# Joining the scan's output to the image group by group inside the scan, instead of in a pass after it

**Profiler page.** The page is one execution under the profiler, slowest core; times in us unless marked ns, Lnnn a source line. Parts: engine busy times, 40 slices in busy tenths (PEclk is TensorE's granted clock), DMA queues, the critical chain, the costliest instruction groups (busy, mean ns, idle before and its releaser), DMA issues. The chain is left out here.

```text
span 7624.5 us, 170062 instructions
## 1 busy us (share of the span) xinstructions
PE 6196.3 (81%) x69312; PEld 2682.1 (35%) x69312; DVE 6836.9 (90%) x6229; ACT 5237.0 (69%) x5318; POOL 3433.4 (45%) x1801
## 2 busy tenths in 40 slices
PE   6899999999999999898678888888888888753330
PEld 3333333333333333465233333333333333331210
DVE  7799999999999999899699999999999999865655
ACT  3388888888888888533588888888888888620000
POOL 2000000000000000000389999999999999746556
PEclk9999999999999999999899999999999999975655
DMA  2200000000000000000200000000000000122222
GB/s 42 58 8 8 11 8 8 8 8 11 8 8 8 8 11 5 6 7 7 70 8 6 6 6 6 6 6 6 6 6 6 6 6 6 33 81 68 61 59 70
DMA packets 130880, 146.51 MB, mean 19 GB/s; under 512 B 52524, under 2 KB 111692, under 8 KB 129244
## 3 DMA queue, kind: packets, MB, share of 16 engines
q1 hardware_dynamic: 104160, 82.28, 4.1%
q0 software_dynamic: 24576, 50.36, 2.6%
q10 hardware_dynamic: 1440, 3.75, 0.3%
HBM read 98.55 MB, written 37.75 MB: 18 GB/s over the span
## 5 line engine op out<-in xcount | busy, mean ns | idle before, releaser
L1790 POOL TENSOR_TENSOR k_image<-k_image,s_b 128x1024 f32<-128x1024 f32 x1152 | 2700.7, 2355 | 118.3 <-ACT k_image L1703 83.7
L710 ACT ACTIVATE att_prob<-att_scores,a_bound,a_temp 128x1024 f32<-128x1024 f32 x2048 | 2354.4, 1201 | 422.8 <-PE att_scores L653 422.8
L721 DVE TENSOR_TENSOR att_prob_lo<-att_prob 128x1024 f16<-128x1024 f32 x2048 | 2428.5, 1236 | 139.4 <-ACT att_prob L710 122.9
L638 POOL TENSOR_TENSOR k_image<-k_image,att_rden 48x512 f32 x32 | 67.8, 2118 | 2989.4 <-DVE att_rden L733 2989.4
L1703 ACT COPY k_image<-h_du 128x1024 f32<-128x1024 f32 x1152 | 1166.1, 1012 | 323.1 <-PE h_du L1637 322.5
L1753 DVE TENSOR_TENSOR_SCAN h_state_odd<-h_keep,k_image 128x1024 f32<-128x1024 f32 x576 | 1320.0, 2326 | 0.0
L653 PE MATMUL att_scores<-att_queries,att_keys 32*128 32x512 f16 (+1 forms) x20480 | 1294.1, 377 | 21.3 <-DMA att_queries<-qk_halves 18.6
L1709 ACT ACTIVATE h_keep<-h_keep,h_decay 128x1024 f32<-128x1024 f32 x1152 | 1256.7, 1091 | 75.1 <-PE h_keep L1626 51.5
L670 PE MATMUL att_sums<-att_prob,a_values 128*64 128x512 bf16 x8192 | 1125.1, 395 | 0.0
L1626 PE MATMUL h_keep<-h_rows,h_spread 128*128 128x512 bf16 x2304 | 699.3, 385 | 510.4 <-DVE h_state_odd L1753 262.8
L1637 PE MATMUL h_du<-h_rows,h_spread 128*128 128x512 bf16 x2304 | 701.6, 386 | 35.6 <-DMA h_rows<-parts 33.1
(11 more groups left out here) (295 smaller groups left out, 6699.4 us busy)
## 6 DMA issues: line engine op xcount, KB each, us to landing
y_rows<-h_y_sb SPq DMA_DIRECT2D x1024, 3.0 KB
att_queries<-qk_halves SPq DMA_DIRECT2D x124, 128.0 KB, 2.3
parts<-t_part SPq DMA_DIRECT2D x48, 192.0 KB, 2.5
h_rows<-parts SPq DMA_DIRECT2D x128, 72.0 KB
b_shared<-cells,b_index POOLq DMA_INDIRECT x512
qk_halves<-qkv_hi SPq DMA_DIRECT2D x128, 48.0 KB, 1.6
cells<-b_shared SPq DMA_DIRECT2D x4, 1536.0 KB, 5.1
att_keys<-qk_halves SPq DMA_DIRECT2D x32, 128.0 KB, 2.6
```

Source lines behind the costliest of these rows:

```text
L710: nc.scalar.activation(prob[:, u % RING, :], scores[:, u % SLOTS_S, :], ACT.Exp, bias=bound[:, 0:1], scale=temp[:, 0:1]).then_inc(prob_rea ...
L721: nc.vector.tensor_tensor(prob_lo[:, u % RING, :], prob[:, u % RING, :], prob_hi[:, u % RING, :], ALU.subtract).then_inc(low_ready, 1)
L1790: nc.gpsimd.tensor_tensor(drive[k % 3], du_sb[k % 3], b[:, c * CH:(c + 1) * CH], ALU.mult).then_inc(drive_ready, 1)
```

**Old kernel.**

| what | before |
|---|---|
| median of three executions | 7625.82 us (7624.57 to 7626.71) |
| the profiled execution | 7626.92 us, span 7624.5 us |
| busy in the span | VectorE 90%, TensorE 81%, ScalarE 69%, GpSimd 45% |
| VectorE in 6300 to 6600 us (end of the scan) | busy all 300 us |
| VectorE `bn_stats` in the joining block | 32 of 690 ns, 22.0 us |
| GpSimd additions of absolute weights (L1933) | 412 ns each, eight of them |
| VectorE diagonal (L1763) in the scan | 534 ns each, 16 in a group |
| DMA, 6634 to 6642 us / 6658 to 6666 us | 152 GB/s / 199 GB/s |

**Reference program.**

```python
x = x + _L0_conv_ref(_gn(x), ...)      # attention
x = x + _L1_conv_ref(_gn(x), ...)      # patch filter
x = x + _L2_conv_ref(_gn(x), ...)      # the scan, below
x = x + _L3_conv_ref(_gn(x), ...)      # box filter: two 3x3 convolutions, an integral image, gathers

# _L2: D = 192, L = 4096; delta, Bm, Cm come from the tokens by matrix products
A = -jnp.exp(A_log)
def step(h, inp):
    d_l, u_l, B_l, C_l = inp
    dA = jnp.exp(d_l[:, :, None] * A[None])
    h = dA * h + (d_l * u_l)[:, :, None] * B_l[:, None, :]
    y = jnp.einsum('bdn,bn->bd', h, C_l)
    return (h, y)
_, ys = jax.lax.scan(step, h0, xs)
y = ys.transpose(1, 2, 0) + D_param[None, :, None] * u.transpose(0, 2, 1)
y = y * jax.nn.sigmoid(1.0)
# y, read in memory order as [4096 tokens, 192], is folded back to 48 x 128 x 128
# (a token is a 2 x 2 window of 48 channels) and added to the layer's input
```

**Modification.** In every group but the first, TensorE joins the group before in two halves, one at slot 6 of chunk 2 and one at slot 0 of chunk 3: for each of two places it accumulates in PSUM (a free part of the bank of `picked`) y, the skip term and the kept image, three f32 matmuls with the identity, 128 columns each. ScalarE copies each half to a strip beside the image, and SyncE stores the result to `joined_image` in DRAM. The `select` of slot 6 in chunk 2 moves to slot 7. When the last recurrence is done the image is loaded from `joined_image`, while the last group is joined straight into it, and VectorE takes 16 of the 32 `bn_stats`. The block after the scan keeps the other 16, the clearing (one half of the large clear goes from GpSimd to ScalarE) and the preparing of weights; the additions of the skip term, the transposes and the additions to the image are gone from it. `stats` is now the buffer that the program shares among the layers.

```diff
 ROWS_G = GD * 2 * 3
 HALF_K = P // 2
+JOIN_CHUNK = 2
+JOINS = ((JOIN_CHUNK, 6), (JOIN_CHUNK + 1, 0))
+EARLY_COUNTS = 16
...
         drive, du_sb = room[SLOTS:SLOTS + 3], room[SLOTS + 3:SLOTS + 6]
         masked = [room[SLOTS + 6][:, k * 2 * UNIT:(k + 1) * 2 * UNIT] for k in range(2)]
+        beyond = image[:, (1 + H) * W:ROWS * W]
+        y_in = beyond[:, 0:2 * D].rearrange("p (k f) -> p k f", f=D)
+        kept_px, result = beyond[LO, 2 * D:2 * D + BLK], beyond[HI, 2 * D:2 * D + BLK]
+        y_v, skip_v = (t.rearrange("d l -> (d l)").rearrange("(k p f) -> p k f", p=P, f=D) for t in (y_rows, skip_rows))
+        by_place = lambda t: t.rearrange("c (y a x b) -> c a b y x", a=WIN, b=WIN, x=NT)
         spread_f = state_odd[0:ROWS_G, 0:2 * SLOTS * P // CH + 1, :].rearrange("p s t -> p (s t)")[:, 0:2 * SLOTS * P]
         keep = n.ps("keep", [P, 2, CH])
         du = n.ps("du", [P, CH])
         y = n.ps("y", [P, BLK])
...
         loaded, decayed, negated = n.sem("loaded"), n.sem("decayed"), n.sem("negated")
+        join_loaded, joined, result_copied, result_stored, counted = (n.sem(name) for name in (
+            "join_loaded", "joined", "result_copied", "result_stored", "counted"))
         y_stored = [n.sem("y_stored0"), n.sem("y_stored1")]
         rows_loaded = [n.sem("rows_loaded0"), n.sem("rows_loaded1")]
...
@@ -1593,6 +1605,22 @@
                     sp.dma_start(dst, y_sb[32 * q:32 * q + 4, half, :].rearrange(
                         "b (f t) -> b f t", t=TB)).then_inc(y_stored[half], 16)
 
+            def load_join(g):
+                for stored in y_stored:
+                    sp.wait_ge(stored, (g + 1) * (64 * NCH))
+                    sp.nop(nofuse=True)
+                wait_past(sp, joined, g * 2)
+                sp.nop(nofuse=True)
+                for dst, src in ((y_in[:, 0, :], y_v[:, ds(g, 1), :].rearrange("p k f -> p (k f)")),
+                                 (y_in[:, 1, :], skip_v[:, ds(g, 1), :].rearrange("p k f -> p (k f)")),
+                                 (kept_px, kept_image[:, ds(g * BLK, BLK)])):
+                    sp.dma_start(dst, src).then_inc(join_loaded, 16)
+
+            def store_result(g):
+                sp.wait_ge(result_copied, g * 2 + 2)
+                sp.nop(nofuse=True)
+                sp.dma_start(joined_image[:, ds(g * BLK, BLK)], result).then_inc(result_stored, 16)
...
                             store(g - 1, NCH + c - 2, half)
+                    if c == JOIN_CHUNK and not first:
+                        load_join(g - 1)
+                    if c == JOIN_CHUNK + 1 and not first:
+                        store_result(g - 1)
             load(0, 0)
...
                     store(NG - 1, c, half)
-            for stored in y_stored:
-                sp.wait_ge(stored, NG * NCH * 64)
+            load_join(NG - 1)
+            sp.wait_ge(selected, NG * NCH * UNITS_Y // 2)
+            px = slice((NG - 2) * BLK, (NG - 1) * BLK)
+            sp.wait_ge(result_stored, 16 * (NG - 1))
+            sp.dma_start(image[HI, W + px.start:W + px.stop], joined_image[:, px]).then_inc(returned[4], 16)
...
 
+            def join(g, a, copies):
+
+                pe.wait_ge(join_loaded, g * 48 + 48)
+                pe.wait_ge(y_copied, copies)
+                wait_past(pe, result_copied, g * 2 + a)
+                for b in range(WIN):
+                    for k in range(2):
+                        nc.tensor.matmul(placed[:, b, :], y_in[:, k, :].rearrange("p (c q) -> p q c", q=4)[:, 2 * a + b],
+                                         ident[:, :], start=k == 0, stop=False)
+                    last = nc.tensor.matmul(placed[:, b, :].rearrange("c (y x) -> c y x", x=NT), ident[LO, LO],
+                                            by_place(kept_px)[:, a, b], start=False, stop=True)
...
             def slot_steps(g, c, k, first=False):
 
+                if (c, k) in JOINS and not first and g < NG:
+                    a = JOINS.index((c, k))
+                    join(g - 1, a, (g * NCH + JOIN_CHUNK - 1) * 2 + 1 + a)
                 if not (first and c == 0):
                     gy, cy = (g, c - 1) if c else (g - 1, NCH - 1)
-                    if k % 2 == 0 and k >= 2:
+                    late = JOINS[0][1] if c == JOIN_CHUNK and not first else None
+                    if k % 2 == 0 and k >= 2 and k != late:
+                        if (c, k) == (JOIN_CHUNK + 1, 2) and not first:
+                            pe.wait_ge(result_copied, g * 2)
                         select(gy, cy, k // 2 - 1)
+                    if late is not None and k == late + 1:
+                        pe.wait_ge(result_copied, g * 2 - 1)
+                        select(gy, cy, late // 2 - 1)
                     if k < UNITS_Y:
                         unit(gy, cy, k)
 
@@ -1692,6 +1749,8 @@
...
                 slot_steps(NG, 0, k)
+            for a in range(WIN):
+                join(NG - 1, a, NG * NCH * 2)
...
+            def copy_result(g, a, dst):
+                act.wait_ge(joined, g * 2 + a + 1)
+                nc.scalar.copy(by_place(dst)[:, a], placed.rearrange("c b (y x) -> c b y x", x=NT)).then_inc(result_copied, 1)
...
                         gy, cy = (g, c - 1) if c else (g - 1, NCH - 1)
                         copy_y(gy, cy, (slot - 5) // 3)
+                    if (c, slot) in JOINS and not first:
+                        wait_past(act, result_stored, 16 * (g - 1))
+                        copy_result(g - 1, JOINS.index((c, slot)), result)
 
             copy_du(0, 0)
...
+            act.wait_ge(result_stored, 16 * (NG - 1))
+            for k in range(4):
+                px = slice(k * NPIX // 4, min((k + 1) * NPIX // 4, (NG - 2) * BLK))
+                act.dma_start(image[HI, W + px.start:W + px.stop], joined_image[:, px]).then_inc(returned[k], 16)
             for half in range(2):
                 copy_y(NG - 1, NCH - 1, half)
+            for a in range(WIN):
+                copy_result(NG - 1, a, image[HI, W + (NG - 1) * BLK:W + NG * BLK])
 
...
                 slot_extract(NG, 0, slot)
+            for k in range(EARLY_COUNTS):
+                dve.wait_ge(returned[k // (NG // 4)], 16)
+                nc.vector.bn_stats(stats[HI, k, :], image[HI, W + k * BLK:W + (k + 1) * BLK]).then_inc(counted, 1)
+            dve.wait_ge(counted, EARLY_COUNTS)
...
-                for k in range(2, 4):
-                    px = slice(k * NPIX // 4, (k + 1) * NPIX // 4)
-                    act.dma_start(image[HI, W + px.start:W + px.stop], kept_image[:, px]).then_inc(returned[k], 16)
+                act.wait_ge(cleared, 7)
+                nc.scalar.copy(x_split[32:64, (1 + H // 2) * W:(1 + H) * W].rearrange("p (h w) -> p h w", w=W),
+                               x_split[32:64, 0:W].unsqueeze(1).broadcast_to([32, H // 2, W])).then_inc(gap_zeroed, 1)
                 act.wait_ge(loaded, 160)
                 nc.scalar.activation(w_abs9, w1, ACT.Abs).then_inc(absolute, 1)
                 act.wait_ge(absolute, 1)
...
-                    pool.wait_ge(y_loaded[g % 2], 32 * (g // 2 + 1))
-                    nc.gpsimd.tensor_tensor(sum_rows(y_in, g), sum_rows(y_in, g), sum_rows(skip, g),
-                                            ALU.add).then_inc(y_summed, 1)
-
...
                 for t in (w1, b1[:, :], w2[:, :]):
                     clear(t)
-                add_skip(0)
-                add_skip(1)
-                make(nc.gpsimd.memset(all_ones[:, :], 1.0))
                 for t in w_split:
                     clear(t[:, :, :])
-                add_skip(2)
-                pool.wait_ge(loaded, 160)
-                add_skip(3)
+                for px in pads:
+                    clear(x_split[:, px])
+                pool.wait_ge(cleared, 7)
+                clear(x_split[32:64, W:(1 + H // 2) * W])
+                pool.wait_ge(cleared, 8)
+                make(nc.gpsimd.memset(all_ones[:, :], 1.0))
                 pool.wait_ge(absolute, 1)
                 for t in range(1, 9):
                     before = w_abs9[:, 0, :] if t == 1 else w_abs[:, :]
                     make(nc.gpsimd.tensor_tensor(w_abs[:, :], before, w_abs9[:, t, :], ALU.add))
                     pool.wait_ge(made, 1 + t)
-                add_skip(4)
-                for px in pads:
-                    clear(x_split[:, px])
-                add_skip(5)
-                pool.wait_ge(y_summed, 6)
-                clear(x_split[32:64, W:(1 + H // 2) * W])
-                pool.wait_ge(cleared, 8)
-                add_skip(6)
-                pool.wait_ge(y_summed, 7)
-                clear(x_split[32:64, (1 + H // 2) * W:(1 + H) * W])
-                pool.wait_ge(cleared, 9)
-                add_skip(7)
-                pool.wait_ge(y_summed, NSUM)
...
-                for k in range(NTILE):
-                    g = k // PER
-                    if k % PER == 0:
-                        pe.wait_ge(y_summed, g + 1)
-                    if k >= 4:
```

(129 more changed lines are left out.)

3 lines of the change are left out of this document (1 added, 2 removed).

**After the run.** New time over old: 1.0043, so close to no change.

| | before | after |
|---|---|---|
| median | 7625.77 us (7620.99 to 7630.19) | 7659.64 us (7655.10 to 7661.96) |
| ratio | | 1.0043, 95% interval 1.0033 to 1.0054 |
| span of the profiled execution | 7624.5 us | 7657.1 us |

A forecast was written before the change was run, and what follows sets the result against it. VectorE, never idle, was taken to pace the scan. From 7626 us, 28 us saved behind the scan and 20 us added by joins gave 7618 us, leaned 2 us lower to 7616 us; range 7592 to 7650 us.

The forecast's parts named there:

- a gain behind the scan: Joining block after the scan: without skip additions, transposes and image additions, statistics end near 6678 instead of 6706, saving 28 us.
- a loss inside it: Scan: two joins in each of 31 groups delay VectorE by 0.65 us a group, 20 us in all.
- Two of its parts: Block behind the scan: its start moves from 6650 to about 6660 us; the old block ended at about 6706 with GpSimd's clears.
- The forecast chain of 18 us: What stays behind the scan: weight loads, a 6.9 us clear, eight additions, a matmul, three VectorE steps; estimated 18 us.
- The hold: TensorE in the scan: a join's six matmuls priced like transposes at 0.19 us each, about 1.2 us.
- What is hidden: TensorE's slack of 0.30 us in a slot: slot 6's delay nearly all fits once the select moves away.
- Which wait ends last: Slot 0 in the scan: delta some 0.7 us late, its exponential later still, VectorE waits perhaps 0.5 us.
- the right danger: Slower case, scan: joins hold TensorE over 2 us, VectorE waits 1.6 us a group, 50 us, 7648 us; slower had chance 0.26.
- ScalarE's copies fit: Scan: ScalarE's copies of the joined halves, 0.4 us like VectorE's reads of the same size, fit.

**Why the prediction was wrong.**

It gave 7616 us (7592 to 7650) with 0.42 for faster; 7659.64 us was measured, 34 us slower. It had two terms, a gain behind the scan and a loss inside it.

**The size of the gain was right, in part by luck: 28 us forecast, 28.8 us in the trace.** The span from the last recurrence to the first use of the normalised image fell from 91.6 to 62.8 us, and with the joins taken out of the scan the whole kernel took 7599.12 us, where the kernel before took 7628.20 us beside it. Two of its parts were off by 10 and 8 us and cancelled. The block behind the scan started 20 us later relative to the last recurrence (38.3 us instead of 18.5), and not 10: the stores of the last group's y were issued until 6707.20 and its loads went out only at 6718.65, 11.4 us later, while the 3 MB of the image came in beside them (before the change half the image was under way there, and the gap was 1.8 us; that the image held the stores was not tried), and the two halves of the last join then took 7.5 us, at a granted clock of 0.50. And the old block did not end at 6706 us with the large clear: GpSimd's last addition of the skip term, the last transposes and additions came behind it, and it handed over to the normalisation at 6714.47. The forecast chain of 18 us was 17.6 us (6729.97 to 6747.61).

**The loss was mis-sized: 20 us forecast, 61.7 us measured.** This term is the failed step, and the main cause of the outcome: each join, six matmuls, holds TensorE for 1.93 us in one piece, which delays the products of the slots behind it (a slot is one recurrence of the scan), and VectorE, which sets the pace of the scan, then waits for them. The forecast was 0.65 us for a group, 0.5 us of it for the second join and little for the first; the trace shows 1.97 us, 0.75 and 1.22. With only two of the six matmuls left in each join, and all copies, waits and transfers kept, the scan was back at 2800.4 us, against 2800.8 before the change. Three things in the term were off.

- *The hold.* It was put at 1.2 us, from 128 transposes of the same 128 columns that kept TensorE busy for 24.9 us, 0.19 us each, much of it at a granted clock of 0.50. The joins are accumulating f32 matmuls, not transposes, and took 1.93 us for six, 0.32 us each, at a granted clock of 1.00; six of the transposes at that clock took 0.86 us. A transpose stands in the trace as one row and such a matmul as two. The Trainium skill (FP8 and Floating Point Precision, TensorE Precision Notes) says that true FP32 takes 4 passes through the array. As an estimate from that, with one column a cycle in each pass, a matmul would take 4 x 128 / 2.4 GHz = 0.21 us; the measured 0.32 us is above it. Taking the price of one kind of instruction for another cost 0.7 us a join.
- *What is hidden.* The forecast compared the join with TensorE's idle 0.30 us in a slot. The hidden part was larger, 1.28 and 1.11 us, more than a glance at TensorE's idle time tells, since the product of a slot is ready before VectorE is due to read it. But all of the hold above it is lost, with a fixed price on top (0.10 us at the first join, 0.40 us at the second). With four of the six matmuls (1.50 us) the scan grew by 35.0 us, with two (0.58 us) not at all: a threshold, not a proportion. Had the hold been 1.2 us as forecast, the same sum would give, as an estimate, 31 x (0.09 + 0.40) = 15 us, near the 20 us forecast. So the error of the hold carries the error of the term.
- *Which wait ends last.* The forecast watched the exponential. 39.1 us of the 48.0 us of VectorE's waits in the scan were for the products of states and C that stand behind the join in TensorE's order, and only 8.9 us for the exponential. In the timeline the first of these products starts at 6575.26, when the join's last matmul has gone in. The Trainium skill (TensorE: Matmul & The Clock Gate, The mechanism) says that matmuls start and end strictly in program order; the trace agrees, since no product started ahead of the join before it.

The prediction had named the right danger: a hold of over 2 us, 1.6 us lost in every group, 7648 us. Even that was priced too low: with a hold of 1.93 us the loss was 1.97 us a group.

**ScalarE's copies fit, as forecast.** With the copy cut to 4 of 64 columns, 0.17 us instead of 0.40, the kernel took 7658.69 us and the scan the same 2862.5 us.

**What the change could have been.** With the same matmuls cut into pieces of half a join, 0.97 us each, behind the products of slots 2 and 4 the kernel took 7613.50 us, 0.9978 of before (0.9968 to 0.9987). With the joins whole in slot 4 the scan was 71.7 us longer than before. Of the 28 us gained behind the scan the halves still give back 11 us. They go to the exponential: it then ends just 0.10 us ahead of its recurrence, and three recurrences of each group start late by 0.07, 0.07 and 0.20 us, 10.7 us in all. So the forecast's wait, the exponential's, is real; it is the smaller one.

**What to carry to other kernels.**

Work put into the slack of a paced loop is priced by its longest uninterrupted hold on an in-order engine, against how far ahead that engine's results are: in this kernel 0.58 us was free, and above 1.1 to 1.3 us every microsecond counted, in every round (1.93 us cost 0.8 to 1.2 us). Cut such work into pieces below the slack before looking for a better slot; two pieces of 0.97 us close together were nearly free, but not wholly (0.35 us a group), since the exponentials of a second engine came with no reserve left. Price each instruction by its own kind and at its own granted clock: an f32 matmul is not a transpose. A one-time gain behind a loop (29 us) is easily outweighed by a small delay in its 31 rounds.

**What the runs showed of the hardware.**

An f32 matmul of 128 columns that accumulates took more than twice the time of an f32 transpose of the same size, at either level of the granted clock. At 1.00 six matmuls of a join took 1.93 us, 0.32 us each, and six transposes 0.86 us, 0.14 us each (the granted clock from 6675.8 to 6676.5 us was 1.00). At 0.50 sixteen transposes took 3.61 us, 0.23 us each; the second row is a stretch of 8 us in which TensorE did nothing else, with the clock third from its end. Both rows are of the kernel before:

```profile
6675.89 0.86 PE L1959 MATMUL w_turned<-k_ident,b_shared 128*48 128x128 f32 x6 [4.30 <-POOL b_shared L1912]
...
6706.00:6714.00 8.00, 3.61 (x16) 2.39 (x16) 6.51 (x14) 0.00 (x0) 0.28 (x1) 0.50 0.00 0
```

In the changed kernel, in the idle stretch behind the scan and at 0.50 of the clock, the six matmuls of a join held TensorE from 6721.77 to about 6725.1, 3.3 us or 0.55 us each:

```profile
6718.00:6726.00 8.00, 3.68 (x14) 2.18 (x15) 0.00 (x0) 0.38 (x1) 0.00 (x0) 0.50 0.18 49
...
6721.77 1.10 PE L1713 MATMUL h_picked<-k_ident,k_image 128*48 128x128 f32 x4 [16.31 <-DMA k_image<-kept_image]
...
6724.41 0.66 PE L1715 MATMUL h_picked<-k_image,k_ident 48*48 48x128 f32 x2
6725.10 0.38 ACT L1780 COPY k_image<-h_picked 48x256 f32<-48x256 f32 x1 [19.27 <-PE h_picked L1715]
```
